# Projection matmuls of a head regrouped around the two denominator steps

**Profile.** The page is one execution under the profiler, slowest core; times in us unless marked ns, Lnnn a source line. Parts: engine busy times, 40 slices in busy tenths (PEclk is TensorE's granted clock), DMA queues, the critical chain, the costliest instruction groups (busy, mean ns, idle before and its releaser), DMA issues.

```text
span 2290.6 us, 26631 instructions; the slowest of 8 cores (2279.2 to 2290.6 us)
## 1 busy us (share of the span) xinstructions
PE 2245.5 (98%) x10528; PEld 1019.4 (45%) x10528; DVE 573.4 (25%) x771; ACT 567.3 (25%) x743; POOL 132.4 (6%) x252
## 2 busy tenths in 40 slices
PE   6999999999999999999999999999999999999998
PEld 3544444444444444444444444444444444444443
DVE  6400045455454566600101000011100000000005
ACT  4411266666666551200000000000000000000003
POOL 0000000000000000000000000000000010000000
PEclk9999999999999999999999999999999999999999
DMA  9720021412314266544444444444444374435446
GB/s 267 165 38 1 10 37 28 65 28 42 60 28 65 37 134 182 142 77 75 80 75 74 79 78 74 76 80 75 74 79 78 65 141 71 83 67 86 74 79 257
DMA packets 61689, 190.49 MB, mean 83 GB/s; under 512 B 21632, under 2 KB 21632, under 8 KB 56448
## 3 DMA queue, kind: packets, MB, share of 16 engines
q0 software_dynamic: 36864, 134.27, 35.3%
q1 hardware_dynamic: 8064, 50.34, 6.3%
q10 hardware_dynamic: 16640, 4.20, 1.1%
HBM read 302.06 MB, written 16.78 MB: 139 GB/s over the span
## 4 chain that ended last, share of the span: by engine, by line
PE 91%; DMA 2%; issue 2%; DVE 2%; ACT 2%; ACTq 1%; DVEq 0%; SPq 0%; POOLq 0%
PE ps L167 91%; ACTq L643 1%; DMA xs<-xb 1%; DMA wvs<-wv 1%; ACT kt L173 0%; DVE xn L634 0%; DVE st L590 0%; ACT tt L170 0%; DVE st L232 0%; DMA ring<-wd 0%; ACT pt L170 0%; DMA we<-wu 0%; DVE st L616 0%; DVE xr L611 0%; ACT pvc L173 0%
## 5 line engine op out<-in xcount | busy, mean ns | idle before, releaser
L167 PE MATMUL ps<-ln3t,we 128*128 128x512 bf16 x3872 | 837.7, 380 | 4.1 <-DMA we<-wu 4.1
L167 PEld LDWEIGHTS ps<-ln3t,we 128*128 128x128 bf16 x3872 | 379.2, 98 | 462.5 <-issue 6.8
L167 PE MATMUL ps<-ln1t,w 128*128 128x512 bf16 x1536 | 371.7, 379 | 3.3 <-ACT kt L173 3.3
L170 ACT ACTIVATE pt<-ps,kon 128x1024 bf16<-128x1024 f32 x256 | 285.1, 1114 | 190.4 <-PE ps L167 190.4
L170 ACT ACTIVATE sil<-ps 128x512 f32<-128x512 f32 x128 | 76.3, 597 | 787.9 <-PE ps L167 787.5
L167 PEld LDWEIGHTS ps<-ln1t,w 128*128 128x128 bf16 x1536 | 148.3, 98 | 189.9 <-issue 15.5
L167 PE MATMUL ps<-wvs,ln1t 128*128 128x512 bf16 x1024 | 226.3, 382 | 3.9 <-DMA wvs<-wv 3.9
L167 PE MATMUL ps<-ring,gb 128*128 128x512 bf16 x1024 | 221.8, 379 | 1.0 <-DMA ring<-wd 1.0
L167 PE MATMUL ps<-ring,ga 128*128 128x512 bf16 x1024 | 222.1, 379 | 0.4
L167 PEld LDWEIGHTS ps<-wvs,ln1t 128*128 128x128 bf16 x1024 | 100.1, 98 | 123.7 <-issue 7.8
L167 PEld LDWEIGHTS ps<-ring,gb 128*128 128x128 bf16 x1024 | 100.1, 98 | 122.1 <-issue 1.5
(11 more groups left out here) (59 smaller groups left out, 883.6 us busy)
## 6 DMA issues: line engine op xcount, KB each, us to landing
ring<-wd POOLq DMA_DIRECT2D x64, 512.0 KB, 6.0
we<-wu POOLq DMA_DIRECT2D x61, 512.0 KB, 5.9
we<-wg POOLq DMA_DIRECT2D x60, 512.0 KB, 6.0
xs<-xb SPq DMA_DIRECT2D x16, 1024.0 KB, 14.8
wvs<-wv POOLq DMA_DIRECT2D x16, 512.0 KB, 12.3
w<-wq POOLq DMA_DIRECT2D x16, 512.0 KB, 6.4
w<-wk POOLq DMA_DIRECT2D x16, 512.0 KB, 6.2
xr<-xb SPq DMA_DIRECT2D x8, 1024.0 KB, 7.0
```

Source lines behind the costliest of these rows:

```text
L167: return op("t", lambda e: e.matmul(dst, lhsT, rhs, start=start, stop=stop), ctr)
L170: return op("s", lambda e: e.activation(dst, src, fn, bias=bias, scale=scale), ctr)
```

**Starting point.**

| | before |
|---|---|
| time, median of 3 runs | 2292.55 us (2291.7 to 2388.56) |
| profiled execution: its time, its span | 2292.51 us, 2290.6 us |
| TensorE (PE) busy | 2245.5 us, 98% |
| VectorE (DVE) busy | 573.4 us, 25% |
| ScalarE (ACT) busy | 567.3 us, 25% |

**Task.**

```python
x = x + layernorm(attn(layernorm(x), w_q, w_k, w_v, w_o))    # 16 heads of 128, softmax
x = x + layernorm(ffn(layernorm(x), w_gate, w_up, w_down))   # silu(gate) * up, 8192 hidden
# x: 4 x 2048 x 2048, float32
```

**Modification.** The list FILL says how many projection matmuls stand in each of a head's 16 steps; LASTFILL is that of the last head. The first six steps still have 32 together. The denominators' two calls move from steps 3 and 6 to steps 2 and 5, so that the first still stands behind 16 and the second behind 32 projection matmuls; the two steps with them now have no projection matmuls, and steps 0, 1, 3 and 4 have eight each. In step 1 the 16th matmul, which ends a projection group, now stands ahead of the last PV of the head before; it stood at the end of step 2.

```diff
-    FILL = [6, 5, 5, 6, 5, 5, 8, 8, 6, 5, 5, 6, 5, 5, 8, 8]
-    LASTFILL = [6, 5, 5, 6, 5, 5, 3, 3, 3, 3, 3, 3, 3, 3, 2, 2]
+    FILL = [8, 8, 0, 8, 8, 0, 8, 8, 6, 5, 5, 6, 5, 5, 8, 8]
+    LASTFILL = [8, 8, 0, 8, 8, 0, 3, 3, 3, 3, 3, 3, 3, 3, 2, 2]
     for h in range(H):
         fills = FILL if h < H - 1 else LASTFILL
         fill = fill_of(h)
         for i in range(16):
             scores(h, i)
-            if h >= 1 and i in (3, 6):
-                denominators(h - 1, 0 if i == 3 else 1, next_bank())
+            if h >= 1 and i in (2, 5):
+                denominators(h - 1, 0 if i == 2 else 1, next_bank())
             for _ in range(fills[i]):
                 next(fill, None)
             if i >= 2:
                 pv(h, i - 2)
             elif h >= 1:
                 pv(h - 1, 14 + i)
```

**Outcome.** New time over old: 1.0022, so close to no change.

| | before | after |
|---|---|---|
| time, median of 15 runs | 2293.21 us | 2297.84 us |
| profiled execution's span, slowest core | 2290.6 us | 2295.3 us |
| TensorE (PE) busy | 2245.5 us | 2245.5 us |
| TensorE's waits for ScalarE's copies, 300 to 850 us | 3.3 us, 15 times | 10.4 us, 15 times |
| first to last exponential of the attention stage | 555.3 us | 560.5 us |

After over before, the time is 1.0022 (95% interval 1.0014 to 1.0031): some 5 us, 0.2%, slower. Executions in which the cores of a die ran at a lower clock, which both kernels have, are left out of the ratios, but not of the medians.

The account below looks back on a forecast made before the run. The prediction took TensorE to bound the attention stage. It summed 2292.5 + 13 us for the PV waits - 3.3 us for removed waits, less up to 1 us of smaller gaps, to 2301 us, range 2294 to 2307.

Parts of the forecast that it names:

- The added wait: First PV of each of 15 heads waits for the `pvc` copy: 0.84 to 1.0 us each, 12.6 to 15 us.
- The removed wait: Behind the first denominators' matmul, the next projection group's 15 waits for ScalarE's copy go: minus 3.3 us.
- Nothing follows from it: Attention stage: exponentials and VectorE's sums have microseconds of slack, so the PV wait causes no further delay; no time added.
- The way to the other side: Denominators' waits cost more than recorded and PV's wait is largely hidden: 3 to 5 us gain, 2289 us; no separate chance.

**Why the prediction was right, and where a term was too small.**

**The cause.** The change is 5 us slower because the first PV of each head after the first now waits for ScalarE's copy of the old head's PV banks, called `pvc`: 0.83 us a head (1.12 in one), 12.9 us in 15 heads. It gives back 7.6 us, 0.45 us in most heads, because the projection groups behind the denominators no longer wait. With the first PV put behind the next eight projection matmuls and all else as in the change, that wait was gone and the kernel took 2285.1 us, against 2297.8 for the change and 2293.2 before.

**The added wait: right, in place and in size.** The prediction counted what stands between a head's last PV and the next head's first: five projection matmuls were taken out of there, and two scores and a denominators' matmul do not cover a copy of 1.02 us that starts 0.32 us after its PV. It gave 0.84 to 1.0 us a head, 12.6 to 15 us. In the trace after, a first PV that could have started at 532.49 starts at 533.32, 0.83 us late, and the 15 waits make 12.9 us: the lower end. The upper end supposed that the copy of a finished projection group, now just ahead of `pvc` on ScalarE, would delay it. It did not: the chain of the profile lists that copy ahead of `pvc`, but `pvc` starts 0.33 us behind its PV's end, against 0.32 before. With two matmuls more in front of PV the loss was 0.41 us a head and the kernel took 2290.9 us.

The Trainium skill (TensorE: Matmul & The Clock Gate, The mechanism) says that matmuls start and end in program order. The trace agrees: behind the held PV, the scores of step 3 start at 533.75, 1.26 us after TensorE could have taken them; with PV moved they start 0.22 us behind the denominators' matmul, and only PV's place in the order had changed.

**The removed wait: right in place, too small in size.** This is the term that made the forecast of 2301 us 3 us too high. The prediction took the 3.3 us that the list of TensorE's waits gives as idle before the projection groups, 0.22 us a head, and up to 1 us for smaller gaps: 4.3 us. Measured by start times, 7.6 us went. An idle time is counted from the end of the record before, and a denominators' matmul has a record of 0.38 us where the next can start 0.216 us after it. By start times the wait cost 0.60 minus 0.216, 0.38 us in most heads and 5.8 us in all. The second denominators' matmuls lost another 0.07 us in each of 14 heads, 1.0 us, which the list of waits doesn't show; that is the prediction's "up to 1 us". The rest, 0.9 us, lay at three single places, 0.45 of it behind the second denominators' matmul in the last head. The added wait was taken from start times and so came out right; the two sides of the sum were counted in different ways. Counted in one way, 12.9 minus 7.6 is 5.3 us; the stage grew by 5.2 and the time by 5.

The Trainium skill (Perfetto Trace Analysis, Tensor Engine Instruction) says that the end of a matmul in a profile is estimated and not observed. What this case shows fits that, but doesn't prove it: matmuls recorded as 0.379 us long start 0.216 us apart, and the change's wait reads 0.68 us by the records and 0.83 by the starts.

**Nothing follows from it: right.** ScalarE's exponentials and VectorE's sums were said to have slack. With steps 2 and 5 still empty of projection matmuls and the first PV moved one step later, TensorE lost nothing between the first and the last exponential, though two exponentials run back to back on ScalarE in the empty step. With only the second half of the change (8, 8, 0 around the second denominators) the kernel took 2291.4 us, no cost; with only the first half 2298.8 us, and its stage was 561.9 us long, 1.4 more than with both. So emptying a step costs nothing in itself; taking the matmuls away from in front of a dependent one does.

**The way to the other side: did not happen, but half of it was true.** A gain, to 2289 us, needed waits at the denominators that cost more than their records and a PV wait that is largely hidden. The first held (7.2 us behind the denominators' matmuls, against 3.3 by the records); the second did not.

**What to carry to other kernels.**

Before moving filler work away from one wait, list every instruction that the same filler covers: here five projection matmuls, with two scores, hid a 1.02 us copy in front of PV, and the wait they left there cost 12.9 us where 7.6 were saved. Work can be kept where it is and the dependent instruction moved instead: the same change with the first PV of each head one step later is 0.35% faster than the kernel before (0.21 to 0.49%). Price a TensorE wait by the distance of start times less the usual distance, on both sides of a sum; the idle time of the records understates it, here by 0.16 us a wait.

**What the runs showed of the hardware that was not expected.**

ScalarE's records of neighbours overlap: after, the `pvc` copy starts at 532.16, 0.50 us after a copy whose record lasts 0.60 us, and in the kernel before an exponential starts at 529.66 while the `pvc` record runs to 529.76. Durations summed along ScalarE's queue give its instructions too late by about 0.1 us each. The prediction allowed 0.17 us for the copy ahead of `pvc`. 0.10 of it is this overlap; another 0.06 is that the copy starts 0.26 us behind its projection group's end (531.66 against 531.40), not 0.32.
